# A fused conditioning and attention kernel: two layer norms move from VectorE to ScalarE, and the front's queues are ordered anew

## The chip, the cores and the metric

The kernel runs on one core of a Trainium2 chip. The time is that of the device for one execution, in microseconds (us), from the first to the last instruction and what lies around them. Five engines run instruction queues of their own and meet through semaphores: TensorE (PE in the profile; its weight loads are PEld), VectorE (DVE), ScalarE (ACT), GpSimd (POOL) and SyncE (SP), which issues most of the transfers. An engine takes its queue strictly in order: a wait at its head holds all that stands behind it.

## The reference

The input x has 8 batches of 256 tokens and 256 features, all in float32. What matters of the reference:

```python
def layernorm(x): return (x - mean(x)) * rsqrt(var(x) + 1e-5)      # over the 256 features

# part 1: conditioning of each token (the tables are looked up by token ids)
xh = layernorm(x)
h  = layernorm(xh * pw_g[id] + pw_b[id]) * cp_g[c] + cp_b[c]
t  = xh * tm_g[c] + tm_b[c]
s  = xh * ms_g[m] + ms_b[m]
# three small networks on the batch's conditions give one more vector each (with a layernorm)
y  = silu(concat(h, t, x, ..., s) * softmax(aw) @ int_W1 + int_b1) @ int_W2 + int_b2
y  = layernorm(y) * int_g + int_be
# part 2: attention with 16 heads of 16 features over the 256 tokens, x = x + attention(y)
# part 3: k = modulated_linear(x), per token: softmax over heads of k k^T, times k; modulated_linear
# part 4: six layers of local attention (window 64) and feed-forward on the result; x = x + part 4
```

## The kernel before

The program has a front (`front`, parts 1 to 3), a barrier of all engines, the six layers (`local_layers`, part 4), a barrier, and the output's transposes (`write_out`).

The front is a software pipeline. `FRONT_STEPS` steps are run through by each engine, and in each step an engine goes through a list of stages; `batches(t, n)` gives a stage to batch q in step n + 8q, `pairs(t, n)` to pair of heads j in step n + j (8 pairs per batch, 64 in all), `quads(t, n)` to every second pair, `once(t, n)` only in step n. The step numbers are private to each engine: all they set is in which order that engine takes its work. Where it has to wait, a semaphore says so. So an engine works at one time on the first part of batch 6, the attention of batch 4 and the third part of batches 2 and 3.

For the steps that the text names:

- GpSimd: `gather` (rows of three tables by indirect transfers, two for each table, line 277; `gather(q, 0)` first copies the indices, line 271), `root` (variance to the power -0.5, line 282), `scale_h`, `scale_t`, `scale_s` (two instructions each, lines 290 to 313), `affine_h` (lines 296, 297), `scale_root` (line 319), `turn_k` (line 325) and `head_out` (line 334, products for four heads; two buffers, so it waits for VectorE's sums two before it).
- VectorE: `x_stats`, `h_stats`, `y_stats` (mean and variance, lines 1074 to 1079), `x_norm`, `h_norm`, `y_norm` (all on line 1085), `y_add` (1112), `take_scales` (1184, the factors of a batch's softmax), `softmax` (the scores' largest, 1190), `project_out` (1213), `token_k` (1232), `head_prod` (1244), `head_scores` (1251), `head_peak`, `head_weights` (1265 to 1267), `head_out` (1274).
- ScalarE: `flip_x/t/s/h` (copies of transposes, 762 to 780), `mixer_silu` (789), `flip_y` (800), `slots`, `q_sizes`, `k_sizes`, `softmax` (exponentials, 857 and 865), `flip_p(j, u)` (copies the transposed probabilities of token half u, 874), `widen`, `inv_rows`, `head_mirror`, `head_exp`, `flip_heads` (908), `heads_out` (915).
- TensorE: `flip_*` (transposes, 405, and 597 for the probabilities), `mixer_hidden` (496), `mixer_out` (506), `slots` (524), `scores` (585), `weigh` (612, probabilities times values for two pairs; ScalarE may write a pair's transposed probabilities only when `weigh` has read the pair that was there), `project_out` (630), `token_k` (647), `heads_out` (661), and for the small networks `net_*`, `style_mm`, `dem_mm`, `dem_flip`.

The chain of a batch in part 1 is: x's statistics, root, norm (xh); `scale_h`, h's statistics, root, `h_norm`, `affine_h`, transposes; `mixer_hidden`, `mixer_silu`, `mixer_out`, `y_add`, y's statistics, root, `y_norm`, transposes, q, k and v. TensorE's transposes and products of this chain share the banks M0 and M1 in the cyclic order of `BANK0` and `BANK1`.

In the layers, SyncE loads two rotary tables and the band mask (three transfers that raise `dma_c` to 48). TensorE and VectorE wait for all three ahead of their first step.

Of the kernel before, what the change touches and what calls it, by code (L numbers as in the profile page):

```python
# [14 lines left out]
P = 128  # L15
# [43 lines left out]
def front_memory(nc, ctx, w_raw):  # L59
# [5 lines left out]
    m = {}  # L65
# [35 lines left out]
    for q in ("x", "h", "y"):  # L101
        m[q + "mv"], m[q + "rs"] = sb(q + "mv", [P, NU, 2]), sb(q + "rs", [P, NU])
# [32 lines left out]
FRONT_STEPS = 139  # L135
# [17 lines left out]
def front(nc, ctx, io, m, ident, state, kept, w_raw, raw_here):  # L153
# [17 lines left out]
    BANK0 = (("dem_row", 8, "w_k", 1), ("flip_y", 6, "y_t", 1), ("flip_heads", 10, "o2_t", 1), ("q1", 6, "q", 2), ("sizes",  # L171
             6, "most", 1), ("flip_x", 5, "x_t", 1), ("flip_s", 5, "cat_s", 1), ("scale_row", 6, "scl", 1), ("mixer_hidden",
             5, "hid", 1), ("inv_rows", 7, "inv", 1))
# [67 lines left out]
    def pool():  # L241
# [96 lines left out]
        for t in range(FRONT_STEPS):  # L338
            for q in batches(t, 50):
                root(q, 'y')  # L340
            for q in batches(t, 41):
                gather(q, 2)
            for q in batches(t, 74):
                turn_k(q)
            for q in batches(t, 80):
                head_out(q, 1, 1)
            for q in batches(t, 56):
                scale_root(q)
            for q in batches(t, 47):
                affine_h(q)  # L350
            for q in batches(t, 40):
                gather(q, 0)
            for q in batches(t, 75):
                head_out(q, 0, 3)
            for _ in once(t, 45):
                net_root(_)
            for q in batches(t, 44):
                scale_s(q)
            for q in batches(t, 80):
                head_out(q, 1, 2)  # L360
            for q in batches(t, 40):
                gather(q, 1)
            for _ in once(t, 28):
                constants(_)
            for q in batches(t, 74):
                head_out(q, 0, 0)
            for q in batches(t, 42):
                scale_t(q)
            for q in batches(t, 41):
                root(q, 'x')  # L370
            for q in batches(t, 74):
                head_out(q, 0, 1)
            for q in batches(t, 74):
# [1997 lines left out]
```

## Time and profile before

| | |
|---|---|
| runs of the kernel | 3293.61, 3293.62, 3301.92 us; median 3293.62 us |
| the profiled execution | 3300.11 us; its span 3298.8 us |
| busy in the span | TensorE 93%, VectorE 80%, ScalarE 77%, GpSimd 63% |
| the front | from 0 to 616.9 us of the span |
| the layers and the output | 616.9 to 3298.8 us |
| mean granted clock of TensorE | 0.96 of full speed; 0.60 to 1.00 in the front |

The page of the profile gives busy time by engine, its course over the span and the costliest groups of instructions. Behind it stand the views of the trace: busy time in chosen stretches, what ended the idle time ahead of instructions (the waits), and the instructions in order of time. A busy time is a sum of durations; idle time says who released the engine.

### The profile page before, as it was taken

How to read it: one execution, taken by the hardware profiler on the slowest of the kernel's cores; microseconds unless marked ns; L12 is line 12 of the kernel's file. 1: busy time of each engine (PE TensorE's matmuls, PEld its weight loads, DVE VectorE, ACT ScalarE, POOL GpSimd, SP SyncE). 2: the span in 40 equal slices, each digit the busy share in tenths (PEclk: the TensorE clock that was granted, in tenths of full speed). 3: DMA queues.
4: the chain of work that ended last, by engine and by line, in shares of the span. 5: the costliest groups of instructions: out<-in, count | busy, mean ns of one | idle time of the engine just before them, and what ended most of it. 6: DMA issues, size and time to landing. Idle time of an engine off the chain costs nothing. (4 is left out here: it accounts for less than half of the span.)

```text
span 3298.8 us, 80718 instructions
## 1 busy us (share of the span) xinstructions
PE 3077.8 (93%) x29936; PEld 2726.8 (83%) x29936; DVE 2645.4 (80%) x5117; ACT 2534.9 (77%) x7059; POOL 2082.1 (63%) x1536
## 2 busy tenths in 40 slices
PE   5888886489999999999999999999999999999997
PEld 4666664379998999998999989999899998999996
DVE  3378988678888888889878898878988878888874
ACT  2787884278787888787878788878788888888884
POOL 5357645666666666667666666666666667676661
PEclk7898996699999999999999999999999999999999
DMA  3111100100000000001000011000100000000000
GB/s 127 55 39 55 49 4 7 41 25 22 2 2 22 32 30 2 1 11 42 30 2 2 3 36 40 7 2 2 37 25 22 2 2 21 33 29 8 5 8 26
DMA packets 27780, 75.04 MB, mean 23 GB/s; under 512 B 4120, under 2 KB 9848, under 8 KB 27256
## 3 DMA queue, kind: packets, MB, share of 16 engines
q1 hardware_dynamic: 22224, 52.63, 5.0%
q0 software_dynamic: 4864, 16.78, 1.6%
q8 instruction: 242, 3.96, 0.5%
q14 instruction: 146, 1.20, 0.1%
q10 hardware_dynamic: 304, 0.47, 0.1%
HBM read 65.68 MB, written 4.19 MB: 21 GB/s over the span
## 5 line engine op out<-in xcount | busy, mean ns | idle before, releaser
L1577 POOL TENSOR_TENSOR turned<-by_cos,turned 128x512 f32<-128x512 f32 x384 | 492.9, 1284 | 843.5 <-DVE turned L2032 843.2
L1581 POOL TENSOR_TENSOR rnorm<-norm,half 128x8 f32<-128x8 f32 x384 | 788.1, 2052 | 0.0
L1835 ACT ACTIVATE prob<-ps_s,ebias,rnorm 128x128 f32<-128x128 f32 x1536 | 682.1, 457 | 62.3 <-DVE ebias L2053 61.6
L2046 DVE TENSOR_REDUCE negmax<-ps_s 128x8 f32<-128x1024 f32 x192 | 235.1, 1225 | 290.6 <-PE ps_s L1658 290.2
L1844 ACT ACTIVATE prob_t<-ps_t 128x512 f32<-128x512 f32 x384 | 230.0, 599 | 226.6 <-PE ps_t L1667 221.9
L2061 DVE TENSOR_TENSOR prob<-prob,rinv 128x512 f32<-128x512 f32 x384 | 376.0, 979 | 13.1
L1604 PE MATMUL ps_qk<-w_hi,x_hi 128*128 128x512 f32 x768 | 336.2, 438 | 18.3 <-DVE turned L2032 9.8
L1743 PE MATMUL ps_f<-hid_hi,w_hi 128*128 128x256 f32 (+1 forms) x1056 | 309.1, 293 | 5.7 <-DVE hid_lo L2107 5.6
L1835 ACT ACTIVATION_READ_ACCUMULATOR prob<-ps_s,ebias,rnorm 128x1 f32 x1536 | 311.4, 203 | 0.0
L1604 PE MATMUL ps_qk<-w_lo,x_hi 128*128 128x512 f32 x768 | 304.5, 396 | 0.0
L1604 PE MATMUL ps_qk<-w_hi,x_lo 128*128 128x512 f32 x768 | 303.8, 396 | 0.0
L2026 DVE TENSOR_TENSOR by_cos<-ps_qk,cos_t 128x512 f32<-128x512 f32 x384 | 265.5, 691 | 41.5 <-ACT sq L1808 39.1
L1743 PE MATMUL ps_f<-hid_hi,w_lo 128*128 128x256 f32 (+1 forms) x1056 | 298.0, 282 | 0.0
L1743 PE MATMUL ps_f<-hid_lo,w_hi 128*128 128x256 f32 (+1 forms) x1056 | 297.9, 282 | 0.0
L1584 POOL TENSOR_TENSOR turned<-turned,rnorm 128x256 f32<-128x256 f32 x384 | 275.7, 718 | 30.1
L1808 ACT ACTIVATE sq<-ps_qk 128x512 f32<-128x512 f32 x384 | 230.7, 601 | 73.4 <-PE ps_qk L1604 69.2
L2032 DVE TENSOR_TENSOR turned<-ps_qk,sin_t 128x256 f32<-128x256 f32 x768 | 286.5, 415 | 0.0
L1825 ACT ACTIVATE qk_t<-ps_t 128x512 f32<-128x512 f32 x384 | 233.2, 607 | 39.9 <-PE ps_t L1629 39.8
L2039 DVE TENSOR_REDUCE sum<-sq 128x8 f32<-128x512 f32 x384 | 259.7, 676 | 0.0
L1629 PE MATMUL ps_t<-ident,turned 128*128 128x128 f32 x1536 | 232.1, 273 | 24.9 <-ACT prob_t L1844 17.4
L1667 PE MATMUL ps_t<-ident,prob 128*128 128x128 f32 x1536 | 242.4, 280 | 1.7 <-DVE prob L2061 1.3
L334 POOL TENSOR_TENSOR prodo<-sc,kd 128x1024 f32<-128x1024 f32 x64 | 167.2, 2621 | 105.3 <-DVE o L1274 58.9
(289 smaller groups left out, 9763.0 us busy)
## 6 DMA issues: line engine op xcount, KB each, us to landing
w_raw<-in_w_qkv SPq DMA_DIRECT2D x24, 768.0 KB, 4.6
w_raw<-in_w SPq DMA_DIRECT2D x12, 693.0 KB, 3.9
w_raw<-in_w_o SPq DMA_DIRECT2D x12, 512.0 KB, 3.3
w_raw<-in_w SPq DMA_DIRECT2D x6, 768.0 KB, 4.4
x_tok<-in_x SPq DMA_DIRECT2D x8, 256.0 KB, 2.7
kept<-x_t SPq DMA_DIRECT2D x8, 256.0 KB, 2.0
w_raw<-kept SPq DMA_DIRECT2D x8, 256.0 KB, 2.9
out<-rows_out SPq DMA_DIRECT2D x8, 256.0 KB, 3.1
```

The lines of the kernel that those rows point to most:

```text
L1577: G.tensor_tensor(turned[:, k, :], by_cos[:, :], turned[:, k, :], ALU.add).then_inc(s["turned"], 1)
L1581: G.tensor_tensor(rnorm[:, i % RR, :], norm2[:, k, :], half[:, :], ALU.pow).then_inc(s["rnorm"], 1)
L1584: G.tensor_tensor(kk, kk, rnorm[:, i % RR, GH:].unsqueeze(2).broadcast_to([P, GH, DH]), ALU.mult).then_inc(s["k_unit"], 1)
L1604: last = E.matmul(out, lhs.bitcast(F32R), w[:, kt, g, columns].bitcast(F32R), start=n == 0, stop=n == len(terms) - 1)
L1667: last = E.transpose(ps_t[:, T(h)], prob[:, i % 2, h, :], ident[:, :])
L1743: last = E.matmul(f[0:cut.stop - cut.start, part * N:(part + 1) * N], w[:, kt, cut].bitcast(F32R), x[:, kt, :].bitcast(F32R), start=n == 0 ...
L1835: last = A.activation(prob[:, k, h, :], half_bank(h % 2, k)[:, T(h // 2)], ACT.Exp, bias=ebias[:, i // NU % 2, k, h:h + 1], scale=rnorm[:, ...
L2026: V.tensor_tensor(by_cos[:, :].rearrange("p (a h d) -> p a h d", a=2, h=GH), qk[:, :].rearrange("p (a h d) -> p a h d", a=2, h=GH), cos_t[ ...
L2032: last = V.tensor_tensor(heads(turned[:, k, cut]), heads(qk[:, cut])[:, :, ::-1, :], sn.broadcast_to([P, GH, 2, DH // 2]), ALU.mult)
L2039: V.tensor_reduce(sum2[:, :, 0], sq[:, :].rearrange("p (h d) -> p h d", d=DH), AX.X, ALU.add).then_inc(s["norm2"], 1)
L2046: V.tensor_reduce(negmax[:, k, :, :].rearrange("p u (c o) -> p o u c", o=2), ps_s[:, :, :].rearrange("p o (u c k) -> p o u c k", u=NU, c=2 ...
L2061: V.tensor_tensor(prob[:, k, :, :], prob[:, k, :, :], rinv[:, k, :].unsqueeze(2).broadcast_to([P, GH, P]), ALU.mult).then_inc(s["prob_unit ...
```

## The change

The norms of h and y, `(v - mean) * rstd`, are computed on ScalarE as `v * rstd + (-mean * rstd)`, with scale and bias per token. GpSimd makes the bias behind the root, with two more instructions. x's norm stays on VectorE. Each root of h and y after the first batch waits until ScalarE has finished the norm of the batch before. All queues of the front but SyncE's are ordered anew. In the layers two waits for `dma_c` move from ahead of the first step to the first use. The core of the diff:

```diff
+++ memory
-        m[q + "mv"], m[q + "rs"] = sb(q + "mv", [P, NU, 2]), sb(q + "rs", [P, NU])
+        m[q + "mv"], m[q + "rs"], m[q + "nb"] = sb(q + "mv", [P, NU, 2]), sb(q + "rs", [P, NU]), sb(q + "nb", [P, NU])
-FRONT_STEPS = 139
+FRONT_STEPS = 142
+++ GpSimd
         def root(a, which):
             G.wait_ge(s[which + "var"], a + 1)
-            G.tensor_tensor(m[which + "rs"][:, :], m[which + "mv"][:, :, 1], m["nhalf"][:, 0:NU], ALU.pow
-                            ).then_inc(s[which + "root"], 1)
+            mv, rs = m[which + "mv"], m[which + "rs"]
+            if which == "x":
+                G.tensor_tensor(rs[:, :], mv[:, :, 1], m["nhalf"][:, 0:NU], ALU.pow).then_inc(s["xroot"], 1)
+                return
+            if a:
+                G.wait_ge(s[{"h": "h3", "y": "y"}[which]], a)
+            done(G.tensor_tensor(rs[:, :], mv[:, :, 1], m["nhalf"][:, 0:NU], ALU.pow))
+            done(G.tensor_tensor(m[which + "nb"][:, :], mv[:, :, 0], rs[:, :], ALU.mult))
+            G.tensor_scalar(m[which + "nb"][:, :], m[which + "nb"][:, :], -1.0, None, ALU.mult).then_inc(s[which + "root"], 1)
+++ ScalarE
+        def normalise(a, which, tile, signal):
+            A.wait_ge(s[which + "root"], a + 1)
+            for u in range(NU):
+                last = A.activation(tile[:, u, :], tile[:, u, :], ACT.Identity, scale=m[which + "rs"][:, u:u + 1],
+                                    bias=m[which + "nb"][:, u:u + 1])
+            last.then_inc(s[signal], 1)
+
+        def h_norm(a):
+            normalise(a, "h", hh, "h3")
+
+        def y_norm(a):
+            normalise(a, "y", y, "y")
+++ VectorE (x's norm keeps its two instructions, now written out in x_norm)
-        def h_norm(a):
-            normalise(a, "h", hh, hh).then_inc(s["h3"], 1)
...
-        def y_norm(a):
-            normalise(a, "y", y, y).then_inc(s["y"], 1)
+++ layers: TensorE, score(r)
             if r:
                 E.wait_ge(s["prob"], NU * r)
+            else:
+                E.wait_ge(s["dma_c"], 48)
...
-        E.wait_ge(s["dma_c"], 48)
+++ layers: VectorE, tables(layer)
+            if layer == 0:
+                V.wait_ge(s["dma_c"], 48)
...
-        V.wait_ge(s["dma_c"], 48)
```

The new orders touch some 180 lines of the step lists. What they give, for one batch of a full stretch (`name@q` is a stage for batch q, `@q.p` for its pair of heads p; the batch whose softmax begins is 5):

```
ScalarE before
  flip_p[1]@4.6 flip_s@6 head_mirror[0]@3 flip_p[0]@4.7 flip_h@6 softmax@5.0
  flip_p[1]@4.7 widen@4 mixer_silu@6 flip_p[0]@5.0 softmax@5.1
  flip_p[1]@5.0 inv_rows@4 flip_p[0]@5.1 softmax@5.2
  flip_p[1]@5.1 head_exp[0]@3 flip_p[0]@5.2 softmax@5.3
  flip_p[1]@5.2 flip_y@6 flip_p[0]@5.3 flip_heads@2 softmax@5.4
ScalarE after
  flip_p[1]@4.6 widen@4 softmax@5.0 flip_p[0]@4.7 mixer_silu@6
  flip_p[1]@4.7 softmax@5.1 flip_p[0]@5.0 inv_rows@4 head_mirror[1]@3
  flip_p[1]@5.0 softmax@5.2 flip_p[0]@5.1 head_exp[0]@3 y_norm@6
  flip_p[1]@5.1 softmax@5.3 flip_p[0]@5.2 flip_y@6 h_norm@7 head_exp[1]@3
TensorE before
  scores@5.3 dem_row@4 flip_p[1]@5.1 project_out@4 flip_p[0]@5.2 weigh@5.0
  scores@5.4 flip_p[1]@5.2 flip_y@6 token_k@4 flip_p[0]@5.3
TensorE after
  inv_rows@4 flip_p[1]@5.0 dem_row@4 scores@5.3 flip_p[0]@5.1 project_out@4
  flip_p[1]@5.1 scores@5.4 weigh@5.0 flip_p[0]@5.2 flip_y@6 token_k@4
GpSimd before
  gather[2]@7 root[x]@7 root[y]@6 turn_k@3 head_out[0,0]@3 scale_t@7 head_out[0,1]@3 head_out[0,2]@3 scale_h@7
GpSimd after
  scale_root@5 gather[1]@7 gather[2]@7 head_out[1,1]@2 root[x]@7 head_out[1,2]@2 scale_h@7 root[y]@6 scale_s@7
VectorE before
  head_peak[0]@3 y_add@6 y_stats@6 attention_out@4 softmax@5.3 y_norm@6 x_norm@7 modulate@4 head_weights[0]@3
  project_out@4 head_out[1,3]@2 softmax@5.4 head_scores[1,3]@3 token_k@4
VectorE after
  head_scores[1,2]@3 head_peak[0]@3 x_norm@7 softmax@5.2 head_scores[1,3]@3 y_add@6 head_out[1,1]@2 y_stats@6
  attention_out@4 head_out[1,2]@2 h_stats@7 modulate@4 softmax@5.3 head_weights[0]@3 project_out@4
  head_out[1,3]@2 head_peak[1]@3 token_k@4
```

For batch 0, GpSimd takes `gather(0)`, `gather(1)`, `gather(2)`, `root(x)`, then before: `scale_t`, `scale_h`, `scale_s`, the network's root, `root(h)`, `affine_h`; and after: `scale_h`, `scale_s`, the network's root, `root(h)`, `gather(0)` of batch 1, `scale_t`, `affine_h`. TensorE takes before: `net_flip`, `flip_x`, `flip_t`, `net_bias`, `flip_s`, `flip_h`, `style_mm`, `mixer_hidden`; and after: `flip_x`, `flip_t`, `flip_s`, `net_flip`, `flip_h`, `net_bias`, `mixer_hidden`.

## Rows read from the trace of the kernel before

**Rows 1.** The page: busy time of each engine, its share, instructions.
```profile
PE 3077.8 (93%) x29936; PEld 2726.8 (83%) x29936; DVE 2645.4 (80%) x5117; ACT 2534.9 (77%) x7059; POOL 2082.1 (63%) x1536
```
**Rows 2.** Line 1184; then stretches: length, busy PE, PEld, DVE, ACT, POOL, clock.
```profile
L1184 DVE COPY scl<-bank_m x8: 181/192/193, 85.5 to 491.8; 128x32 f32<-128x32 f32 x8
...
85.50:144.00 58.50, 51.34 (x294) 37.52 (x292) 18.61 (x46) 44.73 (x129) 20.08 (x21) 0.80 0.14 46
144.00:195.95 51.95, 46.23 (x336) 35.07 (x334) 30.89 (x63) 45.26 (x136) 17.82 (x19) 1.00 0.15 47
...
195.95:433.70 237.75, 207.99 (x1370) 156.93 (x1366) 210.01 (x340) 192.42 (x570) 161.59 (x108) 0.93 0.16 47
...
433.70:491.80 58.10, 51.46 (x332) 38.68 (x328) 45.73 (x74) 46.82 (x140) 23.73 (x11) 0.91 0.02 6
491.80:557.90 66.10, 49.80 (x256) 31.96 (x255) 53.96 (x72) 38.02 (x114) 33.68 (x14) 0.64 0.02 9
...
616.90:3298.80 2681.90, 2609.86 (x27104) 2378.76 (x27104) 2213.41 (x4385) 2140.35 (x5903) 1743.47 (x1301) 0.99 0.06 18
```
**Rows 3.** Waits of VectorE and ScalarE, 260 to 440 us: total, times, longest.
```profile
DVE rmax L1190 <- PE bank_scores L585: 7.1, 6, 3.6
DVE o L1274 <- PE bank_m L405: 4.0, 3, 1.3
DVE kx L1232 <- PE bank_m L647: 2.9, 3, 1.2
...
ACT L789 <- PE bank_m L496: 13.8, 3, 6.7
ACT pr_t L874 <- PE bank_ob L612: 8.6, 4, 3.9
```
**Rows 4.** VectorE in order of time: start, duration, engine, line, operation.
```profile
8.29 0.18 DVE L1079 TENSOR_SCALAR xmv<-xmv 128x2 f32<-128x2 f32 x1
...
310.75 1.21 DVE L1244 TENSOR_TENSOR prod<-kx 128x1024 f32<-128x1024 f32 x1
...
323.30 2.71 DVE L1079 TENSOR_SCALAR xmv<-xmv 128x2 f32<-128x2 f32 x1
...
336.12 0.73 DVE L1085 TENSOR_SCALAR y<-y,ymv,yrs 128x256 f32<-128x256 f32 x2
336.77 0.73 DVE L1085 TENSOR_SCALAR xh<-x_tok,xmv,xrs 128x256 f32<-128x256 f32 x2
...
348.03 4.24 DVE L1244 TENSOR_TENSOR prod<-kx 128x1024 f32<-128x1024 f32 x2
```
**Rows 5.** ScalarE in order of time, idle time and its releaser in brackets.
```profile
341.13 0.60 ACT L874 ACTIVATE pr_t<-bank_pb 128x512 f32<-128x512 f32 x1 [3.90 <-PE bank_ob L612]
...
344.98 1.04 ACT L800 ACTIVATE y_t<-bank_m,fcols 128x256 f32<-128x256 f32 x2
```
**Rows 6.** GpSimd in order of time.
```profile
314.64 0.18 POOL L271 COPY idc<-ids 128x6 int32<-128x6 int32 x1
315.10 1.07 POOL L277 DMA_INDIRECT pw<-in_t_pw,idc  x1 [0.28 <-POOL idc L271]
...
333.38 0.70 POOL L282 TENSOR_TENSOR yrs<-ymv,nhalf 128x2 f32<-128x2 f32 x1 [3.87 <-DVE ymv L1079]
...
348.26 3.19 POOL L334 TENSOR_TENSOR prodo<-sc,kd 128x1024 f32<-128x1024 f32 x1 [1.53 <-DVE o L1274]
```
**Rows 7.** The fill, in order of time: GpSimd's first scale_t, TensorE's mixer.
```profile
24.67 1.27 POOL L304 TENSOR_TENSOR tt<-xh,ct 128x512 f32<-128x512 f32 x1 [10.40 <-DMA ms<-in_t_ms,idc]
...
47.10 3.76 PE L496 MATMUL bank_m<-cat,w_mix 128*128 128x256 f32 x8
```
**Rows 8.** The drain and the first layer, in order of time.
```profile
599.07 9.16 POOL L334 TENSOR_TENSOR prodo<-sc,kd 128x1024 f32<-128x1024 f32 x4 [0.36 <-DVE sc L1267]
...
622.28 0.29 DVE L2151 CAST w_hi<-hidden 64x256 fp32r<-64x256 f32 x1 [2.22 <-DMA band<-in_band]
...
624.00 0.77 PE L1604 MATMUL ps_qk<-w_hi,x_hi 128*128 128x512 f32 x1 [8.44 <-DVE x_lo L2016]
```

More of the change, by code:

```diff
@@ L338, in pool @@
         for t in range(FRONT_STEPS):
-            for q in batches(t, 50):
-                root(q, 'y')
[L341 to L348, printed above, removed]
+            for q in batches(t, 45):
+                root(q, 'h')
+            for q in batches(t, 44):
+                scale_s(q)
@@ new lines, in pool @@
+            for q in batches(t, 82):
+                head_out(q, 1, 1)
+            for q in batches(t, 84):
+                head_out(q, 1, 3)
+            for q in batches(t, 47):
+                scale_t(q)
+            for q in batches(t, 43):
+                scale_h(q)
+            for _ in once(t, 55):
+                dem_root(_)
+            for q in batches(t, 79):
+                head_out(q, 0, 3)
+            for q in batches(t, 80):
+                head_out(q, 1, 0)
+            for q in batches(t, 42):
+                root(q, 'x')
@@ L349, in pool @@
+            for q in batches(t, 71):
+                turn_k(q)
+            for _ in once(t, 6):
+                constants(_)
+            for q in batches(t, 51):
+                root(q, 'y')
             for q in batches(t, 47):
                 affine_h(q)
[L351 to L365, printed above, removed]
-                head_out(q, 0, 0)
[L367 to L373, printed above, removed]
-                head_out(q, 0, 2)
@@ L375, in pool @@
[L375 to L384 removed]
+            for q in batches(t, 76):
+                head_out(q, 0, 0)
     def pe():
@@ L670, in pe @@
+            for _ in once(t, 3):
+                net_hidden(_)
+            for j in pairs(t, 53):
+                scores(j)
             for q in batches(t, 53):
                 flip_most(q)
+            for q in batches(t, 52):
+                sizes(q)
+            for q in batches(t, 47):
+                mixer_out(q)
+            for q in batches(t, 50):
+                slots(q, 0, 0)
+            for q in batches(t, 52):
+                project_v(q)
+            for k in quads(t, 57):
+                weigh(k)
@@ new lines, in act @@
+            for j in pairs(t, 56):
+                softmax(j)
+            for q in batches(t, 85):
+                heads_out(q)
+            for j in pairs(t, 57):
+                flip_p(j, 0)
+            for q in batches(t, 74):
+                head_exp(q, 0)
+            for q in batches(t, 51):
+                flip_y(q)
+            for _ in once(t, 19):
+                net_silu(_)
+            for q in batches(t, 48):
+                mixer_silu(q)
+            for q in batches(t, 53):
+                q_sizes(q)
@@ new lines, in dve @@
+            for q in batches(t, 65):
+                token_k(q)
+            for q in batches(t, 53):
+                yk_most(q)
+            for q in batches(t, 67):
+                head_scores(q, 0, 1)
+            for q in batches(t, 71):
+                head_peak(q, 0)
+            for q in batches(t, 39):
+                x_norm(q)
+            for j in pairs(t, 53):
+                softmax(j)
+            for q in batches(t, 72):
+                head_weights(q, 0)
+            for _ in once(t, 24):
+                constants(_)
@@ L1382, in dve @@
[L1382 to L1393 removed]
+                head_out(q, 1, 2)
     sp()
```

388 lines of the change are left out of this document (173 added, 215 removed).

## The prediction

> **What bounds the kernel now.** I read the whole first, then the part that the change touches, then the waits in it. The span is 3298.8 us and the profiled execution 3300.1 us, so 1.3 us lie around the span; the median of the runs is 3293.6 us, 6.5 us below this execution. TensorE is busy for 93% of the span [rows 1], but that is an average over a front of 616.9 us and six attention and feed-forward layers of 2681.9 us, where it is busy for 2610 us [rows 2]. The layers get one small edit. All else falls on the front, so I cut the front where each batch's softmax factors arrive (line 1184, eight times, the first at 85.5 and the last at 491.8 us) and read the busy time of every stretch [rows 2].
>
> Four kinds of stretch are to be seen there. The fill, up to the first arrival at 85.5 us, is a chain for batch 0. In the next two (58.5 and 51.95 us) VectorE has little to do (18.6 and 30.9 us), while TensorE is busy for 51.3 and 46.2 us and ScalarE for 44.7 and 45.3. The same work takes 6.5 us more in the first of them, at a granted clock of 0.80 against 1.00. In the four full stretches, 195.95 to 433.7 us, VectorE is busy for 210.0 of 237.75 us: of a mean stretch of 59.4 us it works 52.5 and idles 6.9. TensorE is busy for 52.0 us of it, ScalarE for 48.1, GpSimd for 40.4. So VectorE comes first, with TensorE and ScalarE close behind. The last two (58.1 and 66.1 us) and the 59 us from 557.9 to the front's end at 616.9 drain the pipeline.
>
> What VectorE waits for in the full stretches: scores from TensorE (7.1 us in 180), the attention output's bank (4.0) and the keys of the third part (2.9). ScalarE waits in the same 180 us for the mixer's product (13.8) and for the product of probabilities and values (8.6) [rows 3].
>
> **The change, part by part.** *Two norms leave VectorE.* The pair for y takes 0.73 us and lets the next start after 0.65 [rows 4]; h has the same form. That is 1.3 us less per batch of what bounds the full stretches: 5.2 us for four, if nothing else moves.
>
> *They come to ScalarE.* No row shows that instruction from SBUF; the nearest is the same form (identity with scale and bias per partition, 128x256, two of them) from PSUM, 1.04 us [rows 5]. I take it, 2.1 us per batch; the lower end is VectorE's 0.73. ScalarE rises from 48 to 50 us of 59, which VectorE's 51 still covers. Without that cover it would cost the 2.1 us per batch itself.
>
> *GpSimd gets two small instructions behind each root*, each behind a semaphore of its own. The nearest row is the copy of the indices, 0.18 us and 0.28 us until the next starts [rows 6]; if each took as long as the root of y, 0.70 [rows 6], they would be twice that. I take 0.5 us each, so 1.0 us per norm and 2 us per batch on an engine with 19.0 us idle in a mean full stretch. For the chain of y and h the sum is 1.0 plus 0.3 (1.04 against 0.73), 1.3 us later per norm. In the full stretches each result has a place in ScalarE's queue that VectorE's pace leaves room for; in the fill it is bare.
>
> *The waits.* ScalarE now waits for the roots. Behind the norm of y stand, in its queue, the second copy of transposed probabilities of a pair of heads and the next exponentials, for which TensorE and VectorE wait in turn. GpSimd's root of y used to run after 3.87 us of idling [rows 6], so at once; now a head output and the two instructions of scale_h stand ahead of it. VectorE's normalisation of x keeps its wait, but has the GpSimd gathers of two tables and a head output ahead of its root. Laying one batch out by hand from these durations, the root of x is ready about when VectorE reaches it, and y's norm makes ScalarE wait about 1 us, in a stretch where it afterwards waits for VectorE anyway. I charge nothing.
>
> *The new order of exponentials and copies.* Before, ScalarE took: second copy of pair j-2, first copy of j-1, exponentials of j. The first copy needs the exponentials of its own pair, TensorE's transposes, and on every second pair the product with the values, which TensorE issues behind those transposes: idle of 3.90 us at 341.13 [rows 5]. Now the exponentials of j run ahead of the first copy of j-1, and TensorE issues the product with the values ahead of the next transposes. That hides the transposes and the product behind some 3 us of exponentials. It is worth what waits end last there: nothing where VectorE bounds, up to 6.5 us where TensorE and ScalarE do.
>
> *The fill.* The chain of batch 0: scale_t, two instructions of 1.27 us, ran first at 24.67 us [rows 7] although the norm chain hangs on scale_h. Now scale_h is first, 2.6 us earlier, but affine_h comes behind the next gather and scale_t, and the network's transpose behind the transpose of t. Adding these up, h is transposed near 41 us and the mixer can start near 46.9 instead of 47.10 [rows 7]: the 2.6 us go into a wait for the mixer's bias. The later norm of y adds 1.3 us. I take +1.0 us; between 0 and +3.
>
> *The drain.* VectorE's work after the last keys and GpSimd's eight head outputs at about 2.3 us [rows 8] stay. A peak now fills the wait for the keys (0.8 us) and one reduction (0.3) moves ahead: -0.5 us, between -2 and +2.
>
> *The first layer.* VectorE waits 2.22 us for the band, the last of three transfers behind one semaphore, before it splits the input, and TensorE's first product starts at 624.00 [rows 8]. VectorE's wait moves to the rotary tables and TensorE's to the first scores. The tables have the first product as cover, so 2.2 us go (0 to 2.2).
>
> **The sum.** Fill +1.0. First stretch -3.0, half of the 6.5 us that it stands above the second (0 to -6). Second 0 (+2 to -2). Four full ones: 1.3 us of norms, and of some 4.7 us of waits per batch (14.0 us of [rows 3] over three) a good third, 1.7: together -3.0 each, -12.0 (-5.2, the norms alone, to -20, where 5 of 6.9 idle us and norms go). The sixth -1.5, the seventh, where ScalarE waited much for the product with the values, -2.0 (0 to -3 and -5). Drain -0.5, first layer -2.2. Total -20.2 us. On the profiled execution that is 3300.1 - 20.2 = 3279.9 us; on the median 3293.6 - 20.2 = 3273.4 us. With the ends not all met at once, this case spans -10 to -32 us: 3262 to 3284.
>
> **The rivals.** *ScalarE and TensorE hold the pace.* The norms leave VectorE, and the stretches keep their length, as ScalarE's 2.1 us more eat what the new order frees. For it: TensorE is busy for 52.0 us of a mean full stretch, and ScalarE idles there only behind TensorE. Against: most of its waits are just what the new order takes out. Only the first layer's gain is left: about 3291 us.
>
> *VectorE gets slower beside GpSimd.* An addition to x's variances took 2.71 us during gathers against 0.18 us early on; two products took 4.24 us where one takes 1.21, while GpSimd's head output beside them took 3.19 instead of about 2.3 us [rows 4, 6, 8]. So the two engines disturb each other, and a new order moves what meets what. If y's addition (2.5 us) and one more pair of products (2 us) meet GpSimd in each full batch, 4 x 4.5 = 18 us return: about 3291 us. The opposite, fewer meetings and shorter waits, gives another 12 us: 3257 to 3262 us.
> The Trainium skill (GPSIMD Engine Reference, section 1, Specifications) says that GpSimd shares its SBUF interfaces with VectorE, and names VectorE's instructions with two SBUF inputs or in a two-port mode as those that contend. By that rule the work that the change adds to GpSimd could cost VectorE time again. The trace agrees for the products, by the 4.24 us above.
>
> *Slower: the root of y comes late and ScalarE stands.* Ahead of it in GpSimd's queue are a head output (2.3) and scale_h (2.6, which waits for gathers and x's norm), and the chain is 1.3 us longer: 6.2 us together. With 5 to 6.2 us of it on ScalarE's queue in each of seven batches, 35 to 43 us are added: 3308 to 3316 us. It cancels the gain from 2.9 us per batch on. For it: ScalarE could never be held by a root before. Against: GpSimd idles for 19.0 us of a mean full stretch, and by the layout above y's norm waits about 1 us.
>
> *The change doesn't do what it says*, in that the pipeline was held by the rhythm of single pairs and nothing else: that gives the time of the first rival and is counted there.
>
> **How the numbers follow.** Forecast 0.52, larger gain 0.10, ScalarE and TensorE hold the pace 0.18, disturbance 0.08, late root 0.12. A measurement of this kernel tells 0.3% (9.9 us) from no change: faster means below 3283.7 us. Faster: 0.52 + 0.10, less the forecast's upper edge, 0.60; within: 0.18 + 0.08 and that edge, 0.28; slower: 0.12. The range reaches from the larger gain to just above the two cases at 3291 us: 3257 to 3298; the late root and some of the far ends are left out.
>
> **What would show it.** The factors' arrivals (line 1184) should be about 56 us apart in the middle, and 55 in the first stretch. VectorE should lose 1.3 us of busy time per batch. ScalarE's wait for the product with the values should fall below a third of [rows 3], and its idle time ahead of y's norm stay under 1.5 us per batch. The wait for the band ahead of the input's split should be gone. Wrong would be: intervals of 59 us with more idle time on VectorE (first rival), intervals of 59 us with more busy time on VectorE (second), or idle of 3 us and more on ScalarE that a root of GpSimd ends (third).

## The result and the profile after

The change makes the kernel 12 us faster: 3285.64 us against 3297.85 us (medians of ten runs each, taken in turn), ratio 0.9964 with a 95% interval of 0.9953 to 0.9975. A second series gave 0.9960 (0.9947 to 0.9974). The profiled execution took 3280.98 us, its span 3279.6 us. The forecast was 20.2 us.

The page of the kernel after, engines' busy time; then the busy time in stretches cut, as in [rows 2], where the softmax factors arrive (now line 1199), the last but one being the drain to the front's end at 597.5 us. Columns: length, busy PE, PEld, DVE, ACT, POOL, granted clock, share of the transfers, GB/s:

```profile
PE 3065.4 (93%) x29936; PEld 2717.5 (83%) x29936; DVE 2637.8 (80%) x5085; ACT 2547.5 (78%) x7091; POOL 2090.4 (64%) x1568
...
87.50:144.00 56.50, 49.45 (x288) 36.67 (x289) 17.54 (x43) 46.69 (x133) 21.43 (x25) 0.82 0.17 50
144.00:198.40 54.40, 49.40 (x332) 37.48 (x330) 30.62 (x60) 46.58 (x138) 21.65 (x25) 0.94 0.16 48
198.40:425.00 226.60, 203.00 (x1364) 151.78 (x1364) 202.12 (x323) 197.66 (x585) 159.29 (x120) 0.95 0.15 46
425.00:478.10 53.10, 46.90 (x330) 35.27 (x331) 47.04 (x70) 47.47 (x142) 23.49 (x13) 1.00 0.02 6
478.10:538.00 59.90, 43.22 (x255) 27.54 (x255) 56.90 (x70) 38.88 (x117) 31.77 (x14) 0.77 0.03 10
538.00:597.50 59.50, 13.97 (x39) 9.18 (x37) 45.11 (x47) 8.14 (x21) 37.69 (x16) 0.54 0.00 0
597.50:3279.60 2682.10, 2611.57 (x27104) 2380.94 (x27104) 2212.48 (x4385) 2140.02 (x5903) 1744.89 (x1301) 0.99 0.06 18
```

All that was gained lies in the front; layers and output are as long as in [rows 2] (2681.9 us). In the four full stretches VectorE works 7.9 us less (210.0 to 202.1), ScalarE 5.2 us more (192.4 to 197.7), and 11.2 us are gone. ScalarE's idle time there fell from 45.3 to 28.9 us. Its waits, and VectorE's, in 180 us of these stretches (245 to 425 us; total, times, longest):

```profile
DVE scl L1199 <- PE bank_m L575: 4.5, 3, 2.2
DVE rmax L1205 <- PE bank_scores L592: 3.4, 4, 2.4
...
ACT L809 <- PE bank_m L503: 11.7, 3, 3.9
ACT pr_t L894 <- PE bank_pb L604: 8.8, 7, 3.3
ACT cat L775 <- PE bank_m L412: 1.7, 1, 1.7
ACT hh L792 <- POOL hnb L290: 1.5, 3, 0.6
```

Beside [rows 3]: ScalarE's wait for the product with the values (8.6 us) is gone, and the wait for TensorE's transposes of probabilities has grown to 8.8 us (2.8 us in the 180 us of [rows 3]). Of GpSimd's roots it waits 1.5 us, for h alone, and for y not at all. Before any of that is read as a gain, one must know how far two traces of one kernel lie apart.

### The profile page after: what moved, and what is told of

It reads as the page before. It is cut to its first block and busy times, and to the rows that moved or that the text cites. A ratio compares the mean times of both kernels' runs of the same rounds, so it can differ in the third digit from the quotient of the medians.

```text
span 3279.6 us, 80764 instructions
## 1 busy us (share of the span) xinstructions
PE 3065.4 (93%) x29936; PEld 2717.5 (83%) x29936; DVE 2637.8 (80%) x5085; ACT 2547.5 (78%) x7091; POOL 2090.4 (64%) x1568
## 5 line engine op out<-in xcount | busy, mean ns | idle before, releaser
L1712 PE MATMUL ps_f<-attn_hi,wo_hi 128*128 128x256 f32 x768 | 223.0, 290 | 0.6 <-DVE gate L2136 0.4
```

## The experiments

**The theory at the start** was the prediction's: VectorE holds the full stretches, so the norms' departure pays there, and the new order takes ScalarE's wait away. The rivals: one half of the change carries all; or another engine, or several together, hold the pace, and time is worth something else on each.

### How far do two traces of one kernel lie apart?

```diff
(before_again, after_again: no edit)
```

> The kernel before, unchanged, for a second trace. It tells how far two executions of one kernel lie apart in the front and in the layers. Theory (the front's gain is real and stable, about 15 to 20 us, and the layers scatter by some us around one value): front's end between 613 and 625 us, layers between 2680 and 2690 us, ratio 1.00. Rival (the first trace of before was an unlucky one, and part of the 19 us between the two profiled executions is chance): front's end at 605 to 612 us.

Measured: 3303.39 us against 3300.21 us, ratio 1.0006 (0.9992 to 1.0021). The front ended at 610.5 us, not 616.9; the layers took 2684.0 us. The same two parts of the front in this trace of before:

```profile
196.29:427.50 231.21, 200.54 (x1370) 150.62 (x1366) 208.01 (x340) 192.62 (x570) 162.78 (x108) 0.96 0.16 49
427.50:610.52 183.02, 113.16 (x618) 78.84 (x616) 143.58 (x191) 93.11 (x277) 94.20 (x41) 0.71 0.01 5
```

> The changed kernel once more, to see which part of the 19.1 us between the two profiled executions is the kernel and which part is the spread between executions (medians: 12.2 us). Theory A, the front is 19 us shorter in every execution and the layers give some back or spread: the front ends again at 597 to 598 us of the span, and the span differs by what lies behind it. Theory B, the front itself spreads by several us with the granted clock: its end moves by 3 us or more.

Measured: 3286.09 us, ratio 0.9960 (0.9947 to 0.9974). Its trace (the lines answer to those just shown):

```profile
196.10:426.75 230.65, 204.34 (x1364) 152.31 (x1364) 203.12 (x323) 198.26 (x585) 159.10 (x120) 0.95 0.14 44
426.75:603.50 176.75, 108.88 (x620) 74.70 (x620) 148.98 (x188) 94.53 (x280) 93.04 (x43) 0.75 0.01 5
```

The four full stretches differ by 6.5 us between two traces of before and by 4.1 between two of after. What lies behind them is as long in both traces of before (183.2 and 183.0 us) but differs by 4.3 us between the two of after (172.50 and 176.75). So one pair of traces can't weigh either part of the front to 5 us. Before's own median, too, went from 3297 to 3305 us over the series of this document; runs of different series are best compared by their ratios to the before of their own series.

### Does the moved wait of the first layer matter?

```diff
+++ on before: only this (waits_only); on after: only this undone (after_oldwaits)
-        E.wait_ge(s["dma_c"], 48)      # ahead of the first step, TensorE; the same on VectorE
+            else:                      # in score(r), r == 0; and in tables(0) on VectorE
+                E.wait_ge(s["dma_c"], 48)
```

> The kernel before with only the two waits for the band moved to their first use. By the prediction the ratio is 0.9993 (2.2 us less). By the comparison of the two traces, in which the first product starts 2.35 us sooner behind the barrier but the whole of the layers takes as long as before (2682.1 against 2681.9 us), the gain is given back within the layers: ratio 1.000, and the stretch from the barrier to the end is within 0.5 us of 2681.9 us.

> The kernel after with the two waits for the tables and the band back at their old place. Theory (the moved waits start the first layer 2.3 us sooner and the layers give it back; they're worth nothing): within 0.1% of after, 3283 to 3289 us, first product 7 us behind the barrier instead of 4.7, layers as long as in after. Rival (they cost something in the layers, as they cost 0.1% on top of before, and hide part of the front's gain): 3278 to 3283 us. Rival (they do bring their 2.2 us): 3287 to 3290 us.

Measured: alone 3302.51 us, ratio 1.0010 (0.9992 to 1.0028), the first product 4.7 us behind the front's end instead of 7.1; taken out of after, 3284.70 us, ratio 0.9947 (0.9930 to 0.9963), where after had 0.9960. The edit starts the layers' first product 2.3 us sooner, and nothing of it is found in the time. But 2.3 us are 0.07% of the kernel, less than these intervals tell apart, and the part behind the front scatters by more (2681.9 to 2688.6 us in the three traces with before's front), so whether the layers give it back stays open. In the trace of after the tables still wait for the band behind the input's split (start, duration, engine, line, operation):

```profile
600.72 0.29 DVE L2164 CAST w_hi<-hidden 64x256 fp32r<-64x256 f32 x1
...
602.28 0.77 PE L1615 MATMUL ps_qk<-w_hi,x_hi 128*128 128x512 f32 x1 [6.10 <-DVE x_lo L2030]
...
602.84 0.42 DVE L1978 TENSOR_TENSOR cos_t<-rot_cos,qk_gain 128x256 f32<-128x256 f32 x1 [0.66 <-DMA band<-in_band]
```

### Each half alone

```diff
+++ orders_only: after, with the norms of h and y on VectorE and roots as before
+            for q in batches(t, 48):
+                y_norm(q)                 # VectorE, ahead of head_weights(q, 0)
+            for q in batches(t, 42):
+                h_norm(q)                 # VectorE, behind head_out(q, 0, 1)
+++ norms_only: before, with the norms on ScalarE and the bias from GpSimd
+            for q in batches(t, 42):
+                h_norm(q)                 # ScalarE, behind slots(q, 1, 0)
+            for q in batches(t, 47):
+                y_norm(q)                 # ScalarE, behind head_exp(q, 0)
```

> The changed kernel with the norms of h and y back on VectorE, behind the statistics in its new order; all other new orders kept. If the norms carry the gain on the full stretches (1.3 us of VectorE's time each), this is 5 to 9 us slower than the changed kernel, ratio to before 0.998 to 0.999. If the new orders carry it, it is within 3 us of the changed kernel: ratio 0.996 to 0.997.

> The kernel before, its orders kept, with the norms of h and y on ScalarE behind GpSimd's scale and bias. If VectorE's time is what the gain is, ratio 0.997 to 0.998 (5 to 9 us less). If ScalarE's queue takes it back, 0.999 to 1.002, with idle time of ScalarE ahead of the norms that a root of GpSimd ends.

Measured: the orders alone 3305.92 us, ratio 1.0022 (1.0012 to 1.0033); the norms alone, in the places that I gave them, 3307.79 us, ratio 1.0030 (1.0019 to 1.0041). Each half loses, both together gain 0.4%: the two expectations that split the gain missed. The four full stretches, of the first and of the second:

```profile
196.13:439.95 243.82, 208.96 (x1364) 158.33 (x1364) 209.47 (x339) 190.94 (x569) 151.25 (x104) 0.92 0.13 42
```

```profile
200.75:440.46 239.71, 208.08 (x1370) 157.73 (x1366) 198.84 (x324) 200.14 (x586) 165.90 (x124) 0.91 0.15 47
```

With the norms alone VectorE is busy for 198.8 of 239.7 us, 9 to 13 less than in the traces of before, and the stretches are no shorter. That doesn't show that VectorE's load was without weight, since ScalarE got 7 to 8 us more work there and also waits for the roots of h, which GpSimd now gives it (196 to 440 us; total, times, longest):

```profile
ACT hh L792 <- POOL hnb L290: 10.5, 4, 3.1
```

That is the prediction's third rival, in the norm of h, and with the idle of 3 us that was named as its sign. In after the same wait is 1.5 us, so the new orders took it away. With the orders alone ScalarE waits for VectorE's largest scores, 16.0 us in these 244 (1.1 in before and 0.2 in after, over the same stretches): VectorE's norms now stand ahead of a pair's reduction and most likely make it late. So each half brings a wait that the other half takes away. The drain, on the other hand, is shorter by the orders alone (175.3 us from 439.95 us on, 183 to 185 in three traces of the front of before). The orders need not be all of it: in the VectorE probe below, on before and with its orders, that part took 176.8 us, at a granted clock of 0.77 where those three have 0.71.

### The exchange of exponentials and copies alone, and it alone undone

```diff
+++ swap_only: before; ScalarE, exponentials ahead of the first copy
+            for j in pairs(t, 52):
+                softmax(j)
             for j in pairs(t, 53):
                 flip_p(j, 0)
-            for j in pairs(t, 52):
-                softmax(j)
+++ swap_only: TensorE, scores(j) from step 53 to 52, behind flip_p(j, 1);
+++ weigh(k) ahead of flip_p(j, 0)
+++ after_unswapped: after; flip_p(j, 0) ahead of softmax(j), weigh(k) behind flip_p(j, 0)
```

> The kernel before with one thing of the new order alone: ScalarE takes the exponentials of pair j ahead of the first copy of pair j-1, and TensorE takes the scores one place later and the product with the values ahead of the next first transposes; norms and all other orders stay. Theory A (this swap is the part of the new orders that carries the gain, by taking ScalarE's wait for the product with the values away): 3287 to 3293 us, ratio 0.997 to 0.999, the wait for that product below 3 us where it was 8.6 in 180 us. Theory B (no part gains alone, as VectorE holds the pace of the full stretches as long as it has the norms): within 0.2% of before, 3290 to 3304 us, with VectorE's idle time in the full stretches as before. Theory C (the swap delays the probabilities and the wait goes over to VectorE's scores): slower by 0.3% or more.

> The kernel after with one thing undone: ScalarE takes the first copy of pair j-1 ahead of the exponentials of pair j, and TensorE the product with the values behind the first transposes; all else stays. Theory (the swap is what lets the norms' time be gained; without it ScalarE waits again for transposes and product ahead of each exponentials): 12 us or more slower than after, at or above before, 3298 to 3310 us, ScalarE's waits for TensorE's transposes and product up by 1.5 us and more per batch. Rival (the swap is of no weight, other parts of the order carry the gain): within 3 us of after, 3283 to 3289 us.

Measured: 3513.20 us, ratio 1.0644 (1.0626 to 1.0662), and 3464.64 us, ratio 1.0497 (1.0476 to 1.0518). Neither text foresaw that. A stretch in the first, from the busy times, and then its longest waits in 200 us:

```profile
261.74:350.54 88.80, 67.52 (x332) 48.09 (x332) 45.95 (x82) 47.74 (x139) 33.13 (x22) 0.75 0.06 19
```

```profile
PEld bank_pb L597 <- ACT pr L865: 45.8, 15, 4.3
PE bank_pb L597 <- ACT pr_t L874: 44.1, 18, 3.9
...
ACT pr_t L874 <- PE bank_pb L597: 26.1, 20, 3.8
```

All engines idle in turn: TensorE waits for ScalarE's exponentials and copies, ScalarE for TensorE's transposes. In the one that undoes the exchange ScalarE waits 34.7 us in 200 for the product with the values. So TensorE and ScalarE form a ring, run through once per pair of heads, whose two queues must fit each other and the stages of the batches between them; some 17 to 30 us per stretch hang on it (88.8 us for about 59 in before, 74 to 86 for about 57 in after). The order of before fits, the order of after fits, and half of one in the other does not. What the exchange brings by itself can't be read from either run.

### What is a microsecond worth on each engine?

Seven probes of four kinds make one step of each batch several times, with the same result.

```diff
+++ before_vector_more, after_vector_more: x_norm on VectorE
-            (the two instructions of x's norm)
+            (the same three times, each pair when the one before is done)
+++ before_tensor_more, after_tensor_more: project_out on TensorE
-            for mt in range(KT):
+            for mt in (0, 1, 0, 1):
+++ before_scalar_more, after_scalar_more: flip_y on ScalarE
+            for again in range(3):
                 for kt in range(KT):
                     last = A.activation(y_t[:, kt, :], ...)
+++ after_late_root: root(a, "y") on GpSimd, from the second batch on
+                for _ in range(4):
+                    done(G.tensor_tensor(rs[:, :], mv[:, :, 1], m["nhalf"][:, 0:NU], ALU.pow))
```

> The kernel before with the two instructions of x's norm made three times, each pair behind the one before: some 2.9 us more for VectorE per batch, the same result. Theory V (VectorE holds the pace of the full stretches, as the prediction read its 52.5 busy us of 59.4): the four full stretches grow by most of 4 x 2.9, at least 9 us, and with fill and drain the kernel takes 15 to 25 us more, ratio 1.005 to 1.008. Theory T (TensorE's pace holds them: in nine traces of kernels before and after, the length of the four stretches goes from 225 to 244 us with TensorE's busy time going from 200.5 to 210): VectorE's idle 7 us per stretch take it, the four grow by less than 5 us, the kernel by less than 8 us, ratio below 1.003.

> The kernel before with the eight matmuls of the attention output's projection made twice: 1.9 us more for TensorE per batch at the full clock, up to 3.8 at half of it, the same result. Theory T (TensorE's pace holds the full stretches): they grow by 8 to 12 us, the kernel by 14 to 22 us, ratio 1.004 to 1.007. Theory V (VectorE holds them, TensorE's idle 7 us per stretch take it): less than 5 us for the kernel, ratio below 1.0015. If both this run and its partner with more VectorE work cost their full time, no single engine holds the pace: the queues wait for each other in turn and each us on either counts.

> The kernel before with the two copies that bring y's transpose from PSUM made three times, one pair behind the other: 2.1 us more for ScalarE per batch, what the two norms cost it, the same result. In the fill these 2.1 us are bare. Theory (ScalarE is coupled to TensorE by the copies and exponentials of each pair, so that a good part of each us on it counts, and the norms' move is paid for here): 8 to 17 us more than before, ratio 1.0025 to 1.005. Rival (VectorE's pace covers ScalarE, as the prediction took it): 2 to 5 us more, the fill alone, ratio below 1.0015.

> The kernel after with x's norm made three times on VectorE, as was done to before (where 2.9 us per batch cost 0.3%, some 10 us of 23). Theory (after the norms have left, VectorE has more room and its time counts less than in before): 2 to 8 us more than after, 3288 to 3294 us. Rival (VectorE is the one that the pairs wait for after the change, each us counts): 15 us and more, above 3300 us.

> The kernel after with the matmuls of the attention output's projection made twice, as was done to before (where it cost 0.53%, some 17 us). Theory (TensorE holds the pace after the change as well, as its busy time is as near to the stretch as before): 12 to 22 us more than after, 3298 to 3308 us. Rival (the new rhythm of pairs leaves TensorE slack): less than 6 us more, below 3292 us.

> The kernel after with the two copies that bring y's transpose from PSUM made three times: 2.1 us more for ScalarE per batch, as was done to before, where it cost 0.61% (20 us, more than the 16.8 us added). Theory (the new rhythm of pairs gives ScalarE slack, as it gave VectorE and half of TensorE's; that is why the norms can move there): 4 to 10 us more than after, 3290 to 3296 us, 2.1 us of it in the fill. Rival (ScalarE holds the pace before and after, and the orders gained elsewhere): 15 to 20 us more, 3301 to 3306 us.

> The kernel after with GpSimd's root of y made five times, one behind the other, in the seven later batches: about 3.0 us later per batch for y's norm on ScalarE, the same result. Theory (the norm's place in ScalarE's queue has the slack that the layout gave it, the wait ahead of it is below 1 us): at most 1 us of the 3 counts, the kernel takes 0 to 7 us more than after, 3286 to 3293 us. Rival (the third of the prediction: a late root stops ScalarE with all behind it): 15 to 21 us more, 3301 to 3307 us, and ScalarE idles 2 to 3 us per batch ahead of the norm of y.

| probe | added in 8 batches | on before: ratio to before | on after: ratio to before (after: 0.996), us |
|---|---|---|---|
| VectorE | 12 us (planned as 23) | 1.0030 (1.0014 to 1.0046) | 0.9943 (0.9928 to 0.9959), 3287.9 |
| TensorE | 16 us on before, 12 on after | 1.0053 (1.0033 to 1.0074) | 0.9963 (0.9951 to 0.9976), 3293.1 |
| ScalarE | 17 us | 1.0061 (1.0044 to 1.0077) | 1.0020 (1.0004 to 1.0036), 3304.4 |
| GpSimd, root of y later | some 21 us (7 batches) | | 0.9972 (0.9957 to 0.9987), 3292.3 |

What was added is read from the traces. x's norm, made three times, is one group of six instructions, here on before:

```profile
284.88 2.27 DVE L1085 TENSOR_SCALAR xh<-x_tok,xmv,xrs 128x256 f32<-128x256 f32 x6
```

The two instructions take 0.73 us [rows 4], so the probe adds 1.5 us per batch and not the 2.9 of the expectations, which take the pair's 0.73 us for that of one instruction. In all it is 12 us, where they reckon with 23. The projection's matmuls sum to 39.6 us for 24.1 on before and to 31.0 for 18.8 on after. The three probes on before, on VectorE, ScalarE and TensorE, in the four full stretches:

```profile
199.72:445.60 245.88, 213.21 (x1370) 160.59 (x1366) 220.89 (x356) 192.88 (x570) 160.78 (x108) 0.90 0.14 46
```

```profile
201.70:450.55 248.85, 215.25 (x1370) 162.78 (x1366) 209.22 (x341) 200.45 (x586) 160.36 (x108) 0.90 0.15 45
```

```profile
198.03:453.11 255.08, 221.54 (x1400) 167.24 (x1398) 215.86 (x341) 192.76 (x570) 158.37 (x108) 0.90 0.14 44
```

On before, 8 us more of ScalarE (192.4 to 200.5) made these stretches 11 to 18 us longer than in before's own two traces, and the VectorE probe made them 8 to 15 us longer. Over the kernel (0.1% is 3.3 us), 17 us on ScalarE cost 20 us (15 to 25), 16 us on TensorE cost 17 (11 to 24), and 12 us on VectorE cost 10 (5 to 15). That is 1.2, 1.1 and 0.8 us for each us added, and the intervals overlap: no single engine holds the pace of before, and an added us counts for much on any of the three, the third case that the text on TensorE names. By the planned 23 us VectorE would count for less than half, which the traces don't bear out. Its price holds a second effect: its busy time in the four stretches rose by 11 to 13 us, of which 6 are the probe's, and most of the rest is VectorE's eight products of 1024 elements per partition, 18.0 us in sum for 10.4 and 12.6 in before's two traces. One of them, by itself in the row:

```profile
254.34 3.42 DVE L1246 TENSOR_TENSOR prod<-kx 128x1024 f32<-128x1024 f32 x1
```

Such a product takes 1.21 us elsewhere [rows 4]; beside this one ran two of GpSimd's head outputs, from 252.04 to 256.68 us.

On after, VectorE's 12 us cost 2 us by medians and nothing by ratios, TensorE's 12 cost 0 to 7, but ScalarE's 17 us cost 18 to 20 as before (its busy time in the four stretches rose by 7 to 8 us in both): the expectation of slack on ScalarE missed. VectorE's busy time in the four stretches rose there by some 6 us, just what the probe adds. So the change loosened VectorE and TensorE and left ScalarE the engine that counts in full. Each probe prices a step in its place: it also makes the chain of its batch longer, and how much of a price is that delay the probes on before don't tell apart.

The late root is the third rival made by hand. 21 us cost 6.6 us by medians (4 by ratios), and ScalarE's wait ahead of the norms rose from 1.5 to 8.5 us in 144 to 500 us. That wait, and not one for y, is named in the trace (lines of this kernel are three further on):

```profile
ACT L812 <- PE bank_m L506: 23.2, 6, 3.9
ACT pr_t L897 <- PE bank_pb L607: 12.1, 14, 2.2
ACT hh L795 <- POOL hnb L293: 8.5, 3, 2.8
```

So y's norm has a slack of 3 us in its place, and a later GpSimd queue is felt through h. In after, then, 3 us of delay in a batch's chain cost a third or less, which suggests that ScalarE's price there is for the most part its own time.

### The fill

```diff
+++ after_netflip: TensorE
-            for _ in once(t, 46):
+            for _ in once(t, 45):
                 net_flip(_)
+            for _ in once(t, 45):
+                net_bias(_)               # both ahead of flip_t(0)
+++ after_fill, after_fill_again: this, and GpSimd's gather(1, 0..2) behind affine_h(0)
```

> The kernel after, with the network's transposes and its bias product taken by TensorE ahead of the first batch's transpose of t, where it idles for 21 us. The inputs of both are there at 34.3 us by the trace of after, so the mixer of batch 0 waits for the transpose of h alone and starts near 44.1 us instead of 48.2. Theory (the fill's chain is bare, each us of it counts in full): the first factors arrive at about 83.5 instead of 87.5 us, and the kernel takes 3282 us, 4 us less than after, ratio 0.995. Rival (behind the fill the later batches' gathers or VectorE set the pace and take the gain back): within 1 us of after.

> The kernel after with the network's transposes and bias product early, as in the run that moved them, and with the second batch's gathers behind the first batch's affine step on GpSimd (3.6 us of them stand ahead of it in after). The mixer of batch 0 should start near 41 us instead of 44.1. Theory (each us off the first batch's chain is worth about a third, as those 4.1 us brought some 2): 1 to 2 us faster than that run, 3281 to 3283 us. Rival (the second batch's gathers come late, and its chain is what the pipeline waits for): as slow as after or slower, 3286 us and more, with the second stretch of factors longer by 3 us or more.

> The kernel with the two changes of the fill, unchanged, once more. Its front was as long as that of the run with the first of them alone (595.99 and 595.98 us), since TensorE's bias product ends at 40.4 us and now stands ahead of the transposes; so the theory (it is worth what the earlier mixer alone is worth, 2 to 3 us off after, and the rest of its first ratio is chance): ratio to before 0.993 to 0.996. Rival (it is a step of its own): 0.990 to 0.993.

Measured: 3283.44 us, ratio 0.9939 (0.9923 to 0.9956), for the first; 3278.15 us, 0.9915 (0.9898 to 0.9932), and 3281.28 us, 0.9948 (0.9930 to 0.9967), for the second. In after the mixer starts at 48.18 us; with the first edit, TensorE in order of time:

```profile
35.10 5.29 PE L445 MATMUL bank_ob<-m_t,w_int 128*128 128x8 f32 x24 [0.61 <-DVE m_t L1070]
...
44.08 3.75 PE L503 MATMUL bank_m<-cat,w_mix 128*128 128x256 f32 x8 [0.88 <-ACT cat L787]
```

The start is the one expected (44.1), but the first factors came at 85.9 instead of 87.5 us, so 1.7 of 4.1 us reached them (three traces of after's front have them at 87.5 to 89.7 us). The second edit did not start the mixer sooner (44.15 us): h is ready, but the bias product keeps TensorE until 40.4 us, with the transposes of t and s behind it. The two series of the same kernel differ by 0.33%, so I don't credit the second edit with anything; all three series lie below 0.996, and by medians they are 2 to 8 us below after. The version with the first edit is the one that I would keep: it is 0.6% faster than before (interval 0.4 to 0.8%), and by little, and not for certain, faster than after.

## Why the prediction was right and where it was wrong

The sign, the place (the front) and the range (3257 to 3298 us) held; the size did not: 12 us by the runs, for 20.2. Term by term, as means of three traces of each front (of before, of after, their repetitions, and the two kernels that differ from them only behind the front):

| term | forecast | before | after | change |
|---|---|---|---|---|
| fill | +1.0 | 85.0 | 88.4 | +3.5 |
| first stretch | -3.0 | 58.9 | 54.6 | -4.3 |
| second | 0 | 53.1 | 53.6 | +0.5 |
| four full ones | -12.0 | 236.7 | 228.0 | -8.7 |
| sixth | -1.5 | 58.5 | 53.6 | -4.9 |
| seventh and drain | -2.5 | 125.1 | 120.3 | -4.8 |
| layers and output | -2.2 | 2684.8 | 2685.0 | +0.1 |

The sum of the changes is 18.6 us, near the forecast, while the medians give 12.2. The three traces of before (spans 3298.8, 3294.5, 3313.2) lie, with 1.3 us around them, 5.6 us above the median of its runs on average, those of after (3279.6, 3288.9, 3282.0) 0.8 us below theirs. So the 18.6 us flatter the change, most likely in the full stretches, which scatter by 10 us within before (231.2 to 241.1); which term holds the difference isn't settled.

- *"Which VectorE's 51 still covers."* This is the step that failed: ScalarE's 2.1 us per batch for the two norms were put at nothing, as if VectorE's pace hid them. The runs show the opposite. 17 us on ScalarE cost 20 us on before and 18 to 20 on after, so these 2.1 us count in full; the norms alone made the kernel 10 us slower (6 to 14), where their term was a gain of 5.2 us. By the prices of before, some 17 us of ScalarE cost 20 and some 10 us of VectorE bring 8, which leaves 12, near those 10 though the wait for h's root is in them too.
- *"So VectorE comes first"*, from which the cover was taken, is not borne out either. I took the highest busy share (52.5 of 59.4 us) for the one engine that sets the pace, though TensorE had 52.0 and the two longest waits of [rows 3] were ScalarE's for TensorE. An added us counts for 0.8 on VectorE, 1.1 on TensorE and 1.2 on ScalarE. That VectorE's own time would pay was nearly right; that it alone would was wrong.
- *The size came near by luck.* The new orders, set on top of the norms, took the ratio from 1.0030 to 0.9960 or 0.9964, 22 to 23 us, where all terms but the norms' add up to 15.0; the norms alone cost 10 us where 5.2 were to be gained. Two misses of opposite sign leave 12 us, where 20 were forecast.
- *The norms' durations* were right: single instructions of y take 606 ns on ScalarE, the pair 1.09 us (1.04 taken). The view of that line in after, with min/median/max in ns and what ended the idle time ahead of it in the whole kernel:

```profile
L792 ACT ACTIVATE hh<-hh,hnb,hrs x16: 583/600/624, 33.4 to 396.9; 128x256 f32<-128x256 f32 x16
L792 ACT ACTIVATE y<-y,ynb,yrs x16: 585/606/611, 64.8 to 445.4; 128x256 f32<-128x256 f32 x16
...
  POOL hnb L290: 6.7, 5
  POOL ynb L290: 5.5, 1
```

  The 5.5 us for y are the fill's; behind it y's norm waits for no root. VectorE's busy time fell by 4.9 to 7.9 us in four stretches (5.2). GpSimd's two small instructions take 0.20 and 0.22 us, less than the 0.5 each that I took; only in the first batch did the second take 0.92.
- *The new order.* ScalarE's wait for the product with the values did go, but the wait for the mixer (13.8 to 11.7 us) stayed and the one for transposes (2.8 to 8.8 us) grew beside it. I had the mechanism as a bonus of 1.7 us per batch. The orders as a whole had to pay for the norms on ScalarE first; what the exchange has of that isn't shown, and in the wrong setting it costs 5 to 6%.
- *The fill* was mis-sized, +3.5 for +1.0, with all three traces of after beyond all three of before (87.5 to 89.7 us, 83.5 to 85.9): the network's transposes stand behind t's, and the mixer starts at 48.18 us, not 46.9.
- *The first layer*, -2.2: no run finds it, and none could tell 2.2 us from nothing. Its own bounds said 0 to 2.2; the row of a wait ahead of the first product does not tell what the layers behind make of an earlier start.
- *Sixth stretch and drain* gave 9.7 us where I took 4.0: 183 to 185 us in three traces of before's front, 172 to 177 in three of after's. The orders alone reach that (175.3 us), but so does the VectorE probe with the orders of before (176.8 us), so the cause stays open.
- *The rivals.* "ScalarE and TensorE hold the pace" was right that ScalarE's 2.1 us count, and wrong in its time (3291 us), as the new order freed more than they eat, and in leaving VectorE without weight. The late root did not happen in after: 1.5 us of waits in the full stretches (10.5 with the norms alone), and where I made it 3 us later, a third or less counted, not all of it. VectorE beside GpSimd: its busy time fell by about the norms alone, so no growing disturbance is to be seen in after. The Trainium skill's rule (GPSIMD Engine Reference, section 1, Specifications) that the two share SBUF interfaces speaks of such a cost. The trace of the VectorE probe agrees, with 3.42 us for a product of two SBUF inputs beside a head output and 1.21 without; from before to after GpSimd's busy time in the full stretches went from 161.6 to 159.3 us and VectorE's didn't rise.

## What to carry to other kernels

Busy shares that lie within a few per cent of each other don't tell which engine sets the pace: repeat one harmless step on each engine in turn and price it, before work is moved from one to the other. Take the time that a probe adds from its own trace: a planned 23 us that were 12 would have turned a price of 0.8 into 0.4. Moves and orders have to be tried together, since each half of this change lost alone, and the queues of two engines that hand tiles to and fro for every pair must be reordered as one. For changes under 1%, take the spread of two traces of the same kernel ahead of any reading of their difference.

## What was not expected of the hardware

The granted clock of TensorE in the same stretches differs between executions of the same code, and the length goes with it: 231.2 us at 0.96 of full speed, 237.8 at 0.93 and 241.1 at 0.92, for three traces of the front of before (full speed is 2.4 GHz, the other level 1.2), with TensorE busy for 200.5, 208.0 and 209.7 us. Over the probes it reaches from 255.1 us at 0.90 to 225.9 at 0.98. That last is after with eight more matmuls per batch:

```profile
201.52:427.46 225.94, 204.26 (x1396) 154.36 (x1396) 201.29 (x324) 198.34 (x585) 159.79 (x120) 0.98 0.14 45
```

TensorE did 1396 matmuls there instead of 1364 and was busy for 204.3 us instead of 203.0: the higher clock paid for most of the added work. In the run that spoiled the ring it was granted 0.75, with TensorE busy for 67.5 of 88.8 us. Whether the lower clock makes the stretches long or the idle time of long stretches lowers the clock, these runs don't tell apart; either could make a small wait in the ring cost more than its own length, which isn't shown either.
